# Perceiver block: the last pair's MLP in two halves, and matmuls of constants in two of TensorE's last pauses

## The edit

The MLP of pairs 0 to 14 is as before. For pair 15, the rounding, the clipping, the turning and the copy are each made in two halves of 512 columns; the turned halves go to two PSUM banks (3 and 0), and `down` begins with the first four blocks. The output's scaling and the residual add become one instruction of VectorE in place of one of ScalarE and one of GpSimd. TensorE gets 12 matmuls of constants (128 x 512, bf16, into bank 0, never read) after `up_1(14)` and 10 more after `down(14)`.

```diff
@@ SyncE
+            def store_last():
+                sp.wait_ge(s["last_y_made"], 1)
+                sp.dma_start(out_pair[15], y_sb[1][:]).then_inc(s["y_out1"], 16)
...
-            store(13); store(14); store(15)
+            store(13); store(14); store_last()
@@ TensorE
+            def keep_busy(times):
+                for n in range(times):
+                    pe.matmul(bank(0), ident16[:], hidden16[:].rearrange("p e x n k -> p (e x n k)"), start=True, stop=True)
+            def turn_last_hq():
+                pe.wait_ge(s["hq_t_made"], due(14))
+                pe.wait_ge(s["q2_made"], due(15))
+                for n in range(2):
+                    pe.wait_ge(s["last_hq_made"], n + 1)
+                    t16 = bank((3, 0)[n]).bitcast(BF16)
+                    for c in range(4):
+                        at = (4 * n + c) * P
+                        mm = pe.transpose(t16[:, c * P:(c + 1) * P], hq[:, at:at + P], ident16[:])
+                    mm.then_inc(s["last_hq_t_mm"], 1)
+
+            def last_down():
+                pe.wait_ge(s["y_scaled"], due(14))
+                for c in range(IC):
+                    if c % 4 == 0:
+                        pe.wait_ge(s["last_hq_t_made"], c // 4 + 1)
+                    mm = pe.matmul(bank(2)[:, 0:D], hq_t[:, c, :], w_down_q[:, c, :], start=(c == 0), stop=(c == IC - 1))
+                mm.then_inc(s["down_mm"], 1)
...
-            up_1(14); turn_xq(15); gate_0(15); gate_1(15)
+            up_1(14); keep_busy(12); turn_xq(15); gate_0(15); gate_1(15)
             up_1(15); turn_hq(14); up_0(15); down(14)
-            turn_hq(15); down(15)
+            keep_busy(10); turn_last_hq(); last_down()
@@ VectorE
+            def quantise_last_hidden():
+                for n in range(2):
+                    dve.wait_ge(s["last_rounded"], n + 1)
+                    dve.tensor_scalar(hq[:, n * BANK:(n + 1) * BANK], hidden[:, n, :], MAGIC, QMAX, ALU.subtract, ALU.min)\
+                        .then_inc(s["last_hq_made"], 1)
+            def last_output():
+                dve.wait_ge(s["down_mm"], due(15))
+                dve.wait_ge(s["sd_made"], due(15))
+                dve.wait_ge(s["y_out1"], due_half(13, 16))
+                dve.scalar_tensor_tensor(out=y_sb[1][:], in0=bank(2)[:, 0:D], scalar=sd[:], in1=x2[1][:],
+                                         op0=ALU.mult, op1=ALU.add).then_inc(s["last_y_made"], 1)
...
-            quantise_hidden(15)
+            quantise_last_hidden(); last_output()
@@ ScalarE
+            def round_last_hidden():
+                act.wait_ge(s["qh_made"], due(15))
+                for n in range(2):
+                    act.activation(hidden[:, n, :], hidden[:, n, :], ACT.Copy, scale=qh[:], bias=MAGIC).then_inc(s["last_rounded"], 1)
+            def copy_last_hq_t():
+                for n in range(2):
+                    act.wait_ge(s["last_hq_t_mm"], n + 1)
+                    half = hq_t[:, 4 * n:4 * n + 4, :].rearrange("p c q -> p (c q)")
+                    act.copy(half, bank((3, 0)[n])[:, 0:D].bitcast(BF16)).then_inc(s["last_hq_t_made"], 1)
...
-            gate_tanh0(15); copy_hq_t(14); scale_down_out(14); round_hidden(15)
-            copy_hq_t(15); scale_down_out(15)
+            gate_tanh0(15); copy_hq_t(14); scale_down_out(14); round_last_hidden()
+            copy_last_hq_t()
@@ GpSimd
-            mlp_add(15)
```

More of the change, by code:

```diff
@@ L174, in perceiver_kernel @@
             "var_made3", "xmax_made", "xs_made", "hs_made", "rhs_made", "wscale_made",
-            "wrecip_made", "ch_made", "wclipped", "plast_made", "den1_made", "blocks_cleared",
+            "wrecip_made", "ch_made", "wclipped", "plast_made", "den1_made", "blocks_cleared", "last_y_made", "last_rounded", "last_hq_made", "last_hq_t_mm", "last_hq_t_made",
         )}
```

## The computation

```python
x = x + cross_attention(layernorm(x), ctx_2048)     # keys, values: 1601 context rows and x itself
x = x + latent_attention(layernorm(x))              # 16 heads, causal, low-rank keys and values
x = x + ffn(layernorm(x))

def _quant_act(x):
    s = jnp.max(jnp.abs(x), axis=-1, keepdims=True) / 127.0 + EPS
    return jnp.clip(jnp.round(x / s), -128.0, 127.0), s

def _qlinear(x, w):                                 # weights are rounded to -1, 0, 1
    wq, ws = _quant_weight(w)
    xq, xs = _quant_act(x)
    return jnp.einsum('bsi,oi->bso', xq, wq) * xs * ws

# ffn: 256 -> 1024 -> 256
gate = jax.nn.silu(_qlinear(x, w_gate))
up = _qlinear(x, w_up)
return _qlinear(gate * up, w_down)
```

## Where the time went without the edit

| | before |
|---|---|
| median of 3 runs | 482.77 us (480.44 to 483.62) |
| the profiled execution | 479.63 us, of which span 477.2 us |
| TensorE matmul busy (PE) | 429.8 us, 90% |
| VectorE busy (DVE) | 315.1 us, 66% |
| ScalarE busy (ACT) | 196.9 us, 41% |
| GpSimd busy (POOL) | 192.5 us, 40% |
| mean granted TensorE clock | 0.975 |

### Its profile

One profiled execution on the slowest core, in us unless ns is written; L12 is line 12 of the kernel. 1 busy time (PEld: TensorE's weight loads), 2 busy tenths in 40 slices (PEclk: granted clock), 3 DMA queues, 4 the chain that ended last, 5 costly groups with the idle time before them and its releaser, 6 DMA issues.

```text
span 477.2 us, 15018 instructions
## 1 busy us (share of the span) xinstructions
PE 429.8 (90%) x6308; PEld 277.1 (58%) x6308; DVE 315.1 (66%) x635; ACT 196.9 (41%) x475; POOL 192.5 (40%) x300
## 2 busy tenths in 40 slices
PE   3578899999998999999999999998999999987752
PEld 3245474747575675748575757566575756665421
DVE  0323356567787667777777865776667788888862
ACT  2242140526262534435261625245352636355532
POOL 2102355152636344354344354234713452745321
PEclk9979999999999999999999999999999999998887
DMA  8999999998499795959599999897593532100000
GB/s 283 408 402 340 365 377 335 402 335 264 164 327 379 265 335 198 350 193 346 195 378 341 303 370 344 297 302 274 189 342 126 191 120 91 35 14 1 25 0 22
DMA packets 49297, 119.63 MB, mean 251 GB/s; under 512 B 4560, under 2 KB 31696, under 8 KB 48848
## 3 DMA queue, kind: packets, MB, share of 16 engines
q1 hardware_dynamic: 49232, 118.69, 70.8%
HBM read 116.57 MB, written 2.10 MB: 249 GB/s over the span
## 4 chain that ended last, share of the span: by engine, by line
PE 76%; SPq 9%; DMA 4%; issue 4%; DVE 3%; POOL 1%; ACT 1%; POOLq 0%; DVEq 0%; ACTq 0%
PE PS L389 19%; PE PS L379 16%; PE PS L366 8%; PE PS L372 8%; PE PS L395 5%; SPq L211 4%; PE PS L590 3%; PE PS L626 3%; DMA mixed_sb<-in_ctx_tail 2%; PE PS L715 2%; PE PS L360 2%; PE PS L631 2%; PE PS L534 2%; DMA out<-y_sb 1%; PE PS L560 1%
## 5 line engine op out<-in xcount | busy, mean ns | idle before, releaser
L379 PE MATMUL PS<-ctx_t_sb,q_t 128*32 128x417 f32 x1024 | 96.1, 515 | 6.7 <-issue 3.0
L194 POOL TENSOR_TENSOR k_heads<-k_t,consts_sb 128x512 f32<-128x512 f32 x32 | 34.2, 1080 | 91.9 <-ACT k_t L1263 91.9
L1236 ACT ACTIVATE prob<-PS,minus_max 128x417 f32<-128x417 f32 x64 | 38.0, 607 | 77.7 <-DVE minus_max L873 77.7
L379 PEld LDWEIGHTS PS<-ctx_t_sb,q_t 128*32 128x32 f32 x1024 | 33.0, 109 | 59.9 <-issue 58.0
L389 PE MATMUL PS<-rows_sb,prob_t 128*64 128x256 f32 x512 | 60.6, 383 | 0.2 <-issue 0.2
L1419 POOL TENSOR_SCALAR var_eps<-mean_var 128x1 f32<-128x1 f32 x48 | 10.6, 220 | 106.2 <-DVE mean_var L841 106.2
L389 PEld LDWEIGHTS PS<-rows_sb,prob_t 128*64 128x64 f32 x512 | 35.4, 137 | 19.0 <-issue 3.1
L1305 ACT ACTIVATE hidden<-hidden,numbers 128x1024 f32<-128x1024 f32 x16 | 18.4, 1149 | 57.0 <-DVE numbers L1047 57.0
L1424 POOL TENSOR_SCALAR xn<-x,mean_var,rstd 128x256 f32<-128x256 f32 x32 | 40.1, 1254 | 2.2
L845 DVE STREAM_TRANSPOSE prob_t<-prob 128x1024 f32<-128x1024 f32 (+1 forms) x32 | 32.9, 1035 | 3.6 <-ACT prob L1236 2.5
L972 DVE RECIPROCAL o_t<-PS 128x256 f32<-128x256 f32 x16 | 28.1, 1756 | 10.7 <-PE PS L631 10.1
(11 more groups left out here) (134 smaller groups left out, 889.7 us busy)
## 6 DMA issues: line engine op xcount, KB each, us to landing
rows_sb<-in_ctx_rows SPq DMA_DIRECT2D x64, 512.0 KB, 8.3
ctx_t_sb<-in_ctx_old SPq DMA_DIRECT2D x32, 834.0 KB, 9.9
ctx_t_sb<-in_ctx_new SPq DMA_DIRECT2D x32, 770.0 KB, 11.3
rows_end_sb<-in_ctx_rows SPq DMA_DIRECT2D x32, 512.0 KB, 6.5
x_ln<-in_x SPq DMA_DIRECT2D x16, 128.0 KB, 11.0
last_sb<-in_ctx_last SPq DMA_DIRECT2D x32, 64.0 KB, 9.3
mixed_sb<-in_ctx_tail SPq DMA_DIRECT2D x32, 64.0 KB, 6.0
x_res<-in_x SPq DMA_DIRECT2D x16, 128.0 KB, 7.7
```

What stands on the lines that cost most here:

```text
L194: return eng.tensor_tensor(dst, src.rearrange("p (b k) -> p b k", b=2).unsqueeze(2).to_broadcast([P, 2, GH, HALF]), head_rows.unsqueeze(1) ...
L379: mm = pe.matmul(bank(i)[quarter(g), 0:SLOTS], q_t[:, d, quarter(i)], ctx_t_sb[p % 2][b][:, g, d, :], start=(d == 0), stop=(d == DC - 1))
L1236: ins = act.activation(prob[:, i, 1:1 + SLOTS], bank(i)[:, 0:SLOTS], ACT.Exp, bias=minus_max[:, i:i + 1], scale=1.0 / D ** 0.5, accum_out= ...
```

## On the chip

Run time went down by 1.0%.

The changed kernel takes 476.23 us (median of 6 runs, 475.65 to 477.39). In the same comparison the kernel before takes 482.32 us (6 runs, 478.65 to 483.62). The ratio that the runs support is 0.990, with a 95% interval of 0.9865 to 0.9935, so the change gains between 3.1 and 6.5 us (the two medians alone divide to 0.987). A second comparison of the same two kernels gave 0.9911 (0.9883 to 0.9939).

What follows compares the result with a forecast made beforehand. After pair 14's last `up`, TensorE waits for a chain through VectorE, ScalarE and GpSimd, with DMA nearly idle. Tail 3.1 plus gates 0.4 = 3.5 us off 482.77 gives 479.3 us, range 477.2 to 481.2.

Steps and rivals of the forecast that it cites:

- the term of the tail: Last pair's chain, hidden scale to end of output: 6.96 us falls to about 3.85, so 3.1 us go.
- the term of the gates: Pair 15's four gate matmuls: if the clock holds they give back 0.85 us; 0.4 to 0.85 expected, 0.4 summed.
- The second half ends the chain, which then takes 3.85 us: Tail: two half rounds, second half of later steps, four `down` matmuls, one VectorE pass and gaps, about 3.85 us.
- Ten constants in the second pause keep the last `down` at full clock: Before the last `down`: ten take 2.3 of 3.74 us; at half clock its half costs 0.45 us more.
- Twelve constants in the first pause give back 0.4 to 0.85 us: Before pair 15's gates: twelve fill about 2.7 us, leave 2.1; gates quicken and all of it reaches the end.
- The way to no gain at all: Constants at half clock, 0.47 us each, overrun both pauses by about 1 us each; with slow `down`, 482.0 us.
- The level that the gain was taken from: Whole kernel before the change: 482.77 us, from which the forecast took 3.5 us off.

## Review

### Why the prediction was right, and which of its terms were off

The forecast was 479.3 us from a level of 482.77, a gain of 3.5 us, range 477.2 to 481.2, most likely within 1%. Measured: a ratio of 0.990 (0.9865 to 0.9935), which on 482.77 is 477.9 us, inside the range; the median itself, 476.23 us, lies below its low end. The gain sits on the border of 1%, not well within it. That 3.5 us is close to what the traces show, 2.9 or 3.6 us, is in part luck: the term of the tail was 0.35 us too large, and the term of the gates, entered at 0.4, came out as 0.12 or 0.85.

**The main cause.** The kernel ends in a chain of short steps on different engines, with nothing else to do, and the change shortens that chain. From the end of pair 15's hidden scale to the end of its output it took 6.96 us before and 4.20 us after, in both traces of the changed kernel. Runs with the parts taken away split the 2.76 us: with the halves alone the stretch took 5.82 us (1.14 saved), with the halves and VectorE's single output pass 5.03 (0.79 more), and with the ten matmuls of constants as well 4.20 (0.83 more). With the constants but whole steps and the old output it took 6.13, which is the same 0.83 from the other side. The 1.14 and 0.79 us are steps of one row of kernels, so they sum by construction; VectorE's output without the halves wasn't run. Only the constants' part was measured in both orders, and it is the same in both.

**"The second half ends the chain, which then takes 3.85 us": failed.** The forecast let the chain run through both half rounds, the second half of each later step, and four `down` matmuls. The trace of the changed kernel has it run through the first half of each step (0.73, 0.57, 0.40, 0.59 us), then through all eight `down` matmuls without a stop (1.05), then the output (0.48), with 0.38 us in the gaps: 4.20. The copy of the second half ended 0.34 us after the `down` matmuls had begun, so they never waited for it. A half step costs well over half of a whole one: 0.71 and 0.72 us for the halves of a rounding that took 1.15 whole, 0.585 and 0.591 for those of a copy that took 1.01, 0.56 for the first half of a quantising that took 0.69. So 2.76 us went where 3.1 were forecast.

**"Ten constants in the second pause keep the last `down` at full clock": right in what happens, too low in its price.** Without any constants the eight matmuls took 1.87 us at a granted clock of 0.51, with them 1.03 at 1.00. So it was in every trace: 1.86 to 1.89 us in the three kernels without these ten, 1.03 or 1.05 in the five executions with them. The forecast let only four matmuls stand in the chain and put the slow clock at 0.45 us; all eight do, and the constants are worth 0.83. The halves and the shorter output, which it thus put at 2.65, gave 1.93.

**"Twelve constants in the first pause give back 0.4 to 0.85 us": the range held for two of three traces, and the sum took its low end.** It is either nearly all or nearly nothing. The same program showed both: in one execution the four gate matmuls took 1.77 us and the stage to the hidden scale 7.89, in another 1.04 and 7.16, where 8.01 was the time before; a third, of the old kernel with the constants alone, had 1.04 and 7.16 as well. All four traces without these 12 had the slow gates, 1.89 us. In both executions of the changed kernel the clock was full through the pause, and in the first it fell only once the gates had begun. What decides between the two outcomes stays open. The Trainium skill ("TensorE: Matmul & The Clock Gate", Part 1) says that the monitor which sets the clock runs free of the kernel and that the number of slow matmuls of one and the same kernel therefore varies from run to run; the two traces agree. With 20 constants instead of 12, which leave 0.52 us of the pause empty, the clock held in the one execution that was looked at, and the kernel took 475.03 us against 479.55.

**The way to no gain at all, constants that run at half clock and overrun both pauses: didn't come about.** Twelve took 2.75 us, 0.23 each, in all traces that have them; `up` and `down` just ahead of them had run at full clock (1.03 and 1.05 us). Twenty took 4.48 us, so the eight more cost 1.73 us, 216 ns each. The Trainium skill ("TensorE: Matmul & The Clock Gate", "Wait — 56ns, not 53.3ns?") puts back-to-back matmuls of 512 columns at 215.7 ns at full clock, which agrees with these 216.

**The level that the gain was taken from: off.** In three comparisons the kernel before had medians of 482.32, 479.55 and 480.29 us (6, 25 and 17 runs), so the 482.77 of three runs stood high. The eight profiled executions reached the turn of pair 15's input, ahead of which all of them issue the same work but for the 12 constants, anywhere from 458.56 to 462.23 us. That spread of 3.7 us is as large as the gain, and it was there before the first constant: ScalarE's rounding of pair 14's normalised input, some 6 us ahead of the first constant, began between 447.79 (the kernel without constants) and 451.43 (the one with only the second pause's constants).

```profile
447.79 0.51 ACT L1324 ACTIVATE xn<-xn,numbers 128x256 f32<-128x256 f32 x1 [1.09 <-DVE numbers L1025]
451.43 0.51 ACT L1324 ACTIVATE xn<-xn,numbers 128x256 f32<-128x256 f32 x1 [1.10 <-DVE numbers L1025]
```

Where in the first 448 us it arises wasn't followed.

**What stays open.** The touched stretches account for 2.9 us when the clock falls in the gates (0.12 + 2.76) and 3.6 us when it holds (0.85 + 2.76). The two comparisons gave about 4.8 and 4.3 us, with intervals that begin at 3.1 and 2.9 us. So the traced gain is enough to explain them, but a further gain of up to some 2 us ahead of the end isn't excluded by the times. The profiles give it no support: their start of pair 15's turn is 459.98 before, and 459.41 and 459.80 after. Neither do the parts: without constants the comparison gave 1.2 us (1.9 traced), with the constants alone 1.9 (1.7 traced), with the halves alone 1.0 (1.1 traced).

### What to carry to other kernels

At the end of a program, where one short chain hops between idle engines, follow that chain and price each hop: here the halves gained only until TensorE's work on all eight blocks was the longer path, and a half step cost 0.6 (rounding, copy) to 0.8 (quantising) of a whole one. Ten cheap matmuls into a free bank bought 0.83 us in front of the last `down`, where TensorE otherwise waited 3.2 to 3.7 us. Twelve filled a pause of 4.83 us only halfway and gave their 0.85 us in some executions and not in others. Judge so small a change by the stretch it touches, in several traces: the median of the unchanged kernel alone moved by 2.8 us between comparisons, about as much as the change gains.

### What the runs showed of the hardware that was not expected

- The moment at which the clock falls isn't fixed, neither by the start of a pause nor by its end. In three kernels with nothing in the first pause it stayed at 1.00 through 4.7 us or more of idleness and fell to 0.50 only when TensorE had begun to work again (at about 460.4 us in the kernel before, 5.3 us after the pause began). In a fourth, with the same empty pause of 4.83 us, it fell at about 459.65 us, 2.3 us after the pause had begun and 2.6 us ahead of its end. In the changed kernel it fell at about 460.3 us, behind a pause of 2.24 us, two transposes of 0.28 us and a gap of 0.46 us.
- The fall isn't a property of the program. Two executions of the same changed kernel, with pauses of 2.24 and 1.97 us in the same place, ran the gate matmuls at 0.56 and at 1.00. Whether the 0.27 us or the moment of the pause decided this wasn't tried.
- With the hidden values in halves and no constants, a pause of 3.22 us in front of the last turn left the turn itself at full clock (0.79 us in both cases) and cost the `down` matmuls behind it 0.84 us (1.87 against 1.03).
